# Attention scores computed in two passes, and the first layer's weighted sum moved into the attention stage

**Profile.** How to read it: one execution, slowest core, us unless ns; L and a number is a source line. 1 busy time by engine, 2 the same in 40 slices (tenths; PEclk the granted TensorE clock), 3 DMA queues, 4 the chain that set the end, 5 groups by cost and what they waited for, 6 DMA issues and landing times. The chain is left out here.

```text
span 3538.5 us, 36163 instructions
## 1 busy us (share of the span) xinstructions
PE 2806.9 (79%) x9283; PEld 1352.3 (38%) x9286; DVE 1508.7 (43%) x2889; ACT 868.9 (25%) x1673; POOL 1233.0 (35%) x1071
## 2 busy tenths in 40 slices
PE   5776855899997673057888887698599999999998
PEld 2332322544443331024444443443244444444454
DVE  4999998511110112445555554442123232223232
ACT  3534542100000000014555545200011111111111
POOL 2555554101110003443544443057333333333333
PEclk8989989799998887577999998799799999999999
DMA  4222223100002995802247200135766655666644
GB/s 145 72 66 65 68 60 94 68 19 2 0 0 95 357 350 156 184 5 74 60 126 200 61 1 1 37 147 199 227 139 140 148 111 126 157 153 142 140 92 70
DMA packets 265119, 385.22 MB, mean 109 GB/s; under 512 B 48386, under 2 KB 163587, under 8 KB 265026
## 3 DMA queue, kind: packets, MB, share of 16 engines
q1 hardware_dynamic: 206274, 233.49, 20.9%
q0 software_dynamic: 58752, 150.60, 18.9%
HBM read 245.50 MB, written 151.06 MB: 112 GB/s over the span
## 5 line engine op out<-in xcount | busy, mean ns | idle before, releaser
L1392 PE MATMUL e_psg<-e_wgu,e_xsT 128*128 x1280 | 592.0, 606 | 27.6 <-SPq L1238 15.2
L1271 POOL DMA_INDIRECT out_x<-e_yo,e_dest x160 | 253.0, 1581 | 647.6 <-DMA out_x<-e_yo,e_dest 514.5
L553 PE MATMUL ps_y<-hc,ident 128*128 128x512 f32 x512 | 267.2, 656 | 153.6 <-POOL hc L275 153.4
L275 POOL TENSOR_TENSOR hc<-hs,bcst 128x1024 f32<-128x1024 f32 x128 | 300.3, 2346 | 243.5 <-DVE ps_b L450 241.2
L723 POOL DMA_INDIRECT slots_in<-r_xn,scat x192 | 187.9, 979 | 436.8 <-DVE gath L830 324.2
L1392 PEld LDWEIGHTS e_psg<-e_wgu,e_xsT 128*128 128x128 f32 x1280 | 232.4, 191 | 271.5 <-issue 270.2
L1408 PE MATMUL e_pso<-e_wd,e_hT 128*128 x640 | 300.8, 592 | 0.7 <-DVE e_hT L1336 0.7
L1341 DVE TENSOR_TENSOR e_h<-e_psg,e_sg 128x256 f32<-128x256 f32 x160 | 67.9, 425 | 543.4 <-ACT e_sg L1301 543.4
L456 DVE TENSOR_TENSOR_SCAN hs<-dA,ps_b 128x1024 f32<-128x1024 f32 x128 | 292.6, 2286 | 16.2 <-ACT dA L373 11.8
L1663 POOL TENSOR_SCALAR a_p<-a_p,a_rm 128x496 f32<-128x496 f32 x256 | 169.3, 681 | 289.7 <-DVE a_rm L1976 289.7
L1301 ACT ACTIVATE e_sg<-e_psg 128x256 f32<-128x256 f32 x160 | 61.5, 384 | 676.2 <-PE e_psg L1392 676.2
(11 more groups left out here) (304 smaller groups left out, 3744.8 us busy)
## 6 DMA issues: line engine op xcount, KB each, us to landing
e_xs<-slots_in POOLq DMA_DIRECT2D x160, 272.0 KB, 5.1
slots_in<-zeros SPq DMA_DIRECT2D x160, 256.0 KB, 2.3
bcst<-bc_rows SPq DMA_DIRECT2D x128, 256.0 KB, 4.1
e_wd<-in_wd SPq DMA_DIRECT2D x64, 512.0 KB, 10.0
e_wg<-in_wg SPq DMA_DIRECT2D x16, 1408.0 KB, 8.7
e_wu<-in_wu SPq DMA_DIRECT2D x16, 1408.0 KB, 11.1
e_wgu<-in_wg SPq DMA_DIRECT2D x32, 512.0 KB, 6.1
e_wgu<-in_wu SPq DMA_DIRECT2D x32, 512.0 KB, 7.4
```

The source lines that it names most:

```text
L275: pool.tensor_tensor(hc[:, it % 2, half(h), :], hs[:, it % 2, half(h), :], bc(bcst[:, q, 1, :], 1, HB), ALU.mult).then_inc(sem["hc"], 1)
L553: i = pe.matmul(ps_y[:, t, :], c["ident"][:, :], hc[:, it % 2, t, :], start=False, stop=False, skip_group_check=True)
L1271: pool.indirect_dma_start(out[:, :], bass.IndirectOffsetOnAxis(dest[:, q, 0:1], 0), yo[:, q, :], None, bounds_check=T + P - 1, oob_is_err= ...
L1392: j = pe.matmul(ps_g[:, q % 2, :], xsT[:, q % 2, k, :], wgu[:, bass.ds(e % RING, 1), k, :], start=k == 0, stop=k == KH - 1)
```

**Old kernel.**

| what | value |
|---|---|
| median of the timed runs | 3538.95 us (3538.59 to 3548.74) |
| profiled execution | 3539.96 us, span 3538.5 us |
| TensorE (PE) busy | 2806.9 us, 79% of the span |
| VectorE (DVE) busy | 1508.7 us, 43% |
| ScalarE (ACT) busy | 868.9 us, 25% |
| GpSimd (POOL) busy | 1233.0 us, 35% |
| mean granted TensorE clock | 0.908 |

**Task.**

```python
x = x + _L0_xattn_ref(ctx_1024, _layernorm(x), ...)   # state-space scan
x = x + _L0_ffn_ref(_layernorm(x), ...)               # 32 experts, 4 for each token
x = x + _L1_xattn_ref(_layernorm(x), ctx_1024, ...)   # attention
x = x + _L1_ffn_ref(_layernorm(x), ...)               # 32 experts, 8 for each token

# the end of _L0_ffn_ref
y_pair = ye[sel, posc] * (w * valid)[:, None]
out = shared.at[tok].add(y_pair)

# _L1_xattn_ref; S2 + DCA = 496 + 16 context tokens
def _attn(q, k, v):
    s = jnp.einsum('bhqd,bhkd->bhqk', q, k) * SCALE
    p = jax.nn.softmax(s, axis=-1)
    return jnp.einsum('bhqk,bhkd->bhqd', p, v)
kv_dca = (y_dca @ Wkv_dca + bkv_dca).reshape(b, DCA, 2, H, HD)
k_dca, v_dca = _ln(kv_dca[:, :, 0], kn_dca_w, kn_dca_b), kv_dca[:, :, 1]
q = _ln((x @ Wq + bq).reshape(b, s1, H, HD), qn_w, qn_b)
k = _ln(k_main, kn_w, kn_b)                            # y_main @ Wk + bk, by head
ctx = _attn(qT, k.transpose(0, 2, 1, 3), v.transpose(0, 2, 1, 3))
ctx_dca = _attn(qT, k_dca.transpose(0, 2, 1, 3), v_dca.transpose(0, 2, 1, 3))
return (ctx + ctx_dca) @ Wo + bo
```

**Change tried.** The weighted-sum stage is removed. Its gathers (GpSimd) and additions (VectorE) stand inside attention, with 4 row buffers where there were 8: 16 for the first sequence in the prelude, one more beside each of its queries, the others between the units.

Scores are computed twice. A first pass, five units ahead (`LEAD`), has queries on partitions; VectorE takes maxima from two PSUM banks at a time. The negated maxima of a group are turned by TensorE (`turn_max`) and added to the turned queries (`shifted`). A second pass with keys on partitions gives shifted scores, from which ScalarE writes exponentials straight in the layout of the product with the values; the transposes, their copies and the normalisation of probabilities are gone. Row sums come from two additions on GpSimd for a group and eight products with ones (`total`); VectorE inverts and multiplies the product's result (`inverted`, `weighed`). The dca part has a product of its own (`weigh_d`), queries are multiplied by one more matrix (`mix_q`), the scaling of normalised heads moves from VectorE to GpSimd inside the loop, value biases are added to the result, and the dca keys of all sequences are made at once. Some constants of the routing stage are made in that stage.

```diff
-def combine_stage(nc, c, D, x, route):
...
+    LEAD = 5
...
+    pairs = [(1, i, z) for i in range(LEAD) for z in range(2)]
+    for i in range(NU):
+        pairs += [(2, i, z) for z in range(2)]
+        if i + LEAD < NU:
+            pairs += [(1, i + LEAD, z) for z in range(2)]
+    pair_no = {name: r for r, name in enumerate(pairs)}
...
+                def gather(count):
+                    for _ in range(count):
+                        n = asked[0]
+                        if n >= NB:
+                            pool.wait_ge(sem["used"], n - NB + 1)
+                        pool.indirect_dma_start(rows[:, n % NB, :], None, D["y0"][:, :],
+                                                bass.IndirectOffsetOnAxis(route["gath"][:, n // K0, n % K0:n % K0 + 1], 0))\
+                            .then_inc(got[n % NB], 16)
+                        asked[0] += 1
...
+                def head_norm(name):
                     h = head_no[name]
...
                         .then_inc(sem["rstd"], 1)
+                    pool.wait_ge(sem["rstd"], h + 1)
+                    pool.tensor_tensor(hd[:, h % HR, :, :], hd[:, h % HR, :, :], bc(hr[:, h % HR, :], 2, HD),
+                                       ALU.mult).then_inc(sem["hn"], 1)
...
-                def normalise(i):
...
+                def add_first(G):
+                    pool.wait_ge(sem["exp"], 2 * (TB * G + 2))
+                    if G > 0:
+                        landed(pool, ("SUM", (G - 1) // NG, (G - 1) % NG))
+                    pool.tensor_tensor(acc[:, :, :], pt[:, (TB * G) % SLOTS, :, :], pt[:, (TB * G + 1) % SLOTS, :, :], ALU.add)\
+                        .then_inc(sem["add"], 1)
+
+                def add_second(G):
+                    pool.wait_ge(sem["exp"], 2 * (TB * G + 3))
+                    pool.wait_ge(sem["add"], G + 1)
+                    pool.tensor_tensor(acc[:, :, :], acc[:, :, :], pt[:, (TB * G + 2) % SLOTS, :, :], ALU.add)\
+                        .then_inc(sem["acc"], 1)
...
-                def exponential(i, hh):
...
-                def turned(i, hh):
...
+                def exponentials(i):
+                    top = keys_in(i % TB)
+                    if i >= SLOTS:
+                        G = (i - SLOTS) // TB
+                        landed(act, ("PV", G // NG, G % NG))
+                    for z in range(2):
+                        at = pair_bank(2, i, z)
+                        act.wait_ge(sem["s2"], HG * i + 2 * z + 2)
+                        act.activation(pt[0:top, i % SLOTS, 2 * z:2 * z + 2, :], ps[0:top, at:at + 2, :], ACT.Exp)\
+                           .then_inc(sem["exp"], 1)
...
+                def gathered(count):
+                    for _ in range(count):
+                        n = summed[0]
+                        t, k = n // K0, n % K0
+                        dve.wait_ge(got[n % NB], 16 * (n // NB + 1))
+                        if k > 0:
+                            dve.wait_ge(sem["used"], n)
+                        xt = x[:, t, :]
+                        dve.scalar_tensor_tensor(out=xt, in0=rows[:, n % NB, :], scalar=route["wsel"][:, t, k:k + 1], in1=xt,
+                                                 op0=ALU.mult, op1=ALU.add).then_inc(sem["used"], 1)
+                        summed[0] += 1
...
+                def inverted(b, g):
+                    G = NG * b + g
+                    taken(dve, ("SUM", b, g))
+                    dve.reciprocal(rec[:, :], rec[:, :]).then_inc(sem["recip"], 1)
+
+                def weighed(b, g):
+                    name = ("PV", b, g)
+                    G = NG * b + g
+                    landed(dve, name)
+                    dve.wait_ge(sem["recip"], G + 1)
+                    emptied(dve.tensor_tensor(rec[:, :], ps[:, bank(name), :], rec[:, :], ALU.mult), name)
...
+                        landed(dve, ("WO", b - 2, TB - 1))
+                    emptied(dve.scalar_tensor_tensor(out=oT[:, b % 2, g, :], in0=ps[:, bank(name), :], scalar=bv[:, g:g + 1],
+                                                     in1=rec[:, :], op0=ALU.add, op1=ALU.add), name)
...
-                def maximum(i, hh):
...
-                def invert(i):
...
+                def shifted(b, g):
+                    name = ("AT", b, g)
+                    G = NG * b + g
+                    landed(dve, name)
+                    q = qT[:, G % 3, :]
+                    emptied(dve.scalar_tensor_tensor(out=q, in0=ps[:, bank(name), :], scalar=1.0 / HD, in1=q,
+                                                     op0=ALU.mult, op1=ALU.add), name)
+
+                def maxima(i):
+                    if i >= NU:
+                        return
+                    if i >= 8 and i % TB == 0:
+                        G = i // TB - 2
+                        landed(dve, ("AT", G // NG, G % NG))
+                    for z in range(2):
+                        at = pair_bank(1, i, z)
+                        dve.wait_ge(sem["s1"], HG * i + 2 * z + 2)
+                        dve.tensor_reduce(nm[:, i % 8, 2 * z:2 * z + 2], ps[:, at:at + 2, 0:S2], AX_X, ALU.max, negate=True)\
+                           .then_inc(sem["max"], 1)
+
+                dve.wait_ge(sem["kin"], 16 * 2)
...
+                def mix_q(b, g):
+                    name = ("M", b, g)
+                    at = room(name)
...
+                    done(pe.matmul(ps[:, at, :], mix[:, :], rawq[:, g, :], start=True, stop=True), name)
+
+                def turn_max(b, g):
+                    name = ("AT", b, g)
+                    at = room(name)
+                    G = NG * b + g
+                    pe.wait_ge(sem["max"], 2 * TB * (G + 1))
+                    for j in range(TB):
+                        for hh in range(HG):
+                            i = pe.matmul(ps[hh * HD:(hh + 1) * HD, at, j * P:(j + 1) * P],
+                                          nm[:, (TB * G + j) % 8, hh:hh + 1].to_broadcast([P, HD]), ident[:, :],
+                                          start=True, stop=True, skip_group_check=True, tile_position=(0, hh * HD))
...
+                def scores(i):
+                    if i >= NU:
+                        return
+                    b, g, j = i // NQ, i % NQ // TB, i % TB
...
+                    for z in range(2):
+                        vacant(1, i, z)
+                        for hh in (2 * z, 2 * z + 1):
+                            strip = slice(hh * HD, (hh + 1) * HD)
+                            pe.matmul(ps[:, pair_bank(1, i, z) + hh % 2, 0:S2], qT[strip, (i // TB) % 3, j * P:(j + 1) * P],
+                                      kT[strip, b % 2, g, 0:S2], start=True, stop=True).then_inc(sem["s1"], 1)
+
+                def vacant(which, i, z):
+                    r = pair_no[which, i, z]
+                    if r >= 3:
+                        kind, u, y = pairs[r - 3]
+                        pe.wait_ge(sem["max"] if kind == 1 else sem["exp"], 2 * u + y + 1)
+
+                def shifted_scores(i):
+                    b, g, a = i // NQ, i % NQ // TB, i % TB
+                    if a == 0:
+                        taken(pe, ("AT", b, g))
+                    for z in range(2):
+                        vacant(2, i, z)
+                        for hh in (2 * z, 2 * z + 1):
+                            strip = slice(hh * HD, (hh + 1) * HD)
+                            pe.matmul(ps[0:keys_in(a), pair_bank(2, i, z) + hh % 2, :],
+                                      kT[strip, b % 2, g, a * P:a * P + keys_in(a)], qT[strip, (i // TB) % 3, :],
+                                      start=True, stop=True).then_inc(sem["s2"], 1)
...
+                def total(b, g):
+                    name = ("SUM", b, g)
+                    at = room(name)
+                    G = NG * b + g
+                    pe.wait_ge(sem["acc"], G + 1)
+                    pe.wait_ge(sem["exp"], 2 * TB * (G + 1))
+                    for part in range(2):
+                        for hh in range(HG):
+                            if part == 0:
+                                w, src = one[:, :], acc[:, hh, :]
+                            else:
+                                w, src = one[0:KT, :], pt[0:KT, (TB * G + TB - 1) % SLOTS, hh, :]
+                            m = pe.matmul(ps[hh * HD:(hh + 1) * HD, at, :], w, src, start=part == 0, stop=part == 1,
+                                          skip_group_check=True, tile_position=(0, hh * HD))
+                    done(m, name)
 
...
-                    pe.matmul(ps[:, at, :], dv[:, b, g, :], pdT[:, g % 2, :], start=True, stop=False, skip_group_check=True)
...
+                def weigh_d(b, g):
+                    name = ("DC", b, g)
+                    at = room(name)
...
+                    taken(pe, ("PD", b, g))
+                    done(pe.matmul(ps[:, at, :], dv[half, b // 2, g, :], pdT[half, (NG * b + g) % 2, :], start=True, stop=True), name)
...
-                def turn(i, hh):
...
+                    shifted_scores(i)
...
```

(244 more changed lines are left out.)

878 lines of the change are left out of this document (372 added, 506 removed), and 3 rows, old and new, of the table order.

**Forecast.** TensorE was taken as the loop's nearest bound, busy 120 of some 148 us per sequence. From 3539 us, 105 for the removed stage and 60 for idle time gave 3374; predicted 3370, range 3300 to 3445.

**Effect.** The edit saved 3.4% of the run time.

The changed kernel takes 3419.86 us (median of 8 runs, 3416.25 to 3429.3) against 3539.17 us in the same session: ratio 0.966, interval 0.9643 to 0.9677, about 120 us less. The profiled execution has a span of 3408.9 us.

The account below looks back on a forecast made before the run.

Parts of the forecast that it names:

- Faster: Whole kernel: predicted faster than before with chance 0.95, within 0.3% 0.02, slower 0.03.
- The stage is worth about 105 us: Weighted-sum stage: removing its 115.5 us saves about 105, its gathers and additions moving into attention's prelude and loop.
- The prelude loses about 10 us in sum: Attention's prelude: lengthened by 16 gathers and five score units, shortened by making DCA keys once; 105 of 115.5 us saved.
- TensorE's work stays about the same: Attention loop: 168.6 us of transposes go, second scores, row sums, turned maxima and mixing come; net about zero.
- its idle time in the loop shrinks by 60 us: Attention loop: two passes with a lead of five recover half to two thirds of TensorE's idle time, 15 us per sequence.
- second scores: Attention loop, TensorE: the second set of scores adds about 79 us, against 77.0 for the first set.
- mixing: Attention loop, TensorE: 16 mixing products of about 0.9 us each add 15 us.
- the turning of the maxima: Attention loop, TensorE: 256 short products at 0.165 us each add about 42 us.
- The way to a slower kernel: Attention loop: non-overlapping scores (77 us more per set) and doubled maxima turning (42) give about 3570 us; slower: chance 0.03.
- VectorE too full: Follow-up rival on the loop: any 45 us taken from VectorE gives 15 us or more; no chance given.

**Why the prediction was right in direction and range, and wrong in its terms.**

The main cause: of the 120 us, about 87 come from the new attention with its two score passes, and about 34 from moving the weighted sum out of its stage and into that attention. With the stage put back and the new attention kept, the kernel took 3454.2 us (0.9755 of the time before, the changed kernel 0.966). The other order, the weighted sum moved into the old attention, was not run.

- **Faster, 3300 to 3445 us, likeliest 3370.** Measured 3419.9. The gain was 120 us for 169 forecast. That it fell in the range is partly luck: with the 34 to 44 us that the stage was worth in place of 105, the forecast's sum gives 3435 to 3445, the upper end of the range, and 16 us that the new attention saved in the prelude, not priced by themselves, made up for some of it.
- **The stage is worth about 105 us, its gathers and additions hiding in attention.** This step failed. Attention does start 110.8 us earlier, but the prelude gives 22 us back and the loop 45 (44.7 us longer than with the stage put back); some 44 us are left in the profiled executions, 34 in the timed runs. The step read the busy share of VectorE and GpSimd, under 60%, as room (and counted 48 additions in the loop; 44 stand there). VectorE works in order, and TensorE's next scores wait for the maxima behind the inserted additions: in the loop TensorE waited 30.6 us for maxima, and 6.2 with the stage put back. One stretch shows VectorE waiting 5.6 us for gathered rows, then three additions of 6.3 us, and TensorE idle for 5.3 us. Of the 45 us, 33.5 are TensorE's idle time, and 11.2 are the same matrix products lasting longer at a mean granted clock of 0.94 in place of 0.98. When VectorE still awaited the rows but did not add, the loop fell from 567.9 to 541.5 us, so more than half of the 45 us is the additions; the rest stays with the gathers, and how they cost it is only in part known.
- **The prelude loses about 10 us in sum (105 us counted for a stage of 115.5).** It did (133.8 against 127.6 us, and up to 138.7 in other runs), but as a gain and a larger loss: 16 us saved by the new attention's prelude, 22 to 27 lost to 16 additions on its path, 12 of whose gathers waited for the four buffers.
- **TensorE's work stays about the same, and its idle time in the loop shrinks by 60 us.** Right, but only without the weighted sum in it: with the stage put back TensorE was busy 479.7 of 523.2 us against 484.1 of 587.0, so the idle time fell from 103 to 43.5 us. The waits of 46.1 us for the normalised probabilities and 40.8 for the exponentials are gone; whether the lead of five units or the lost transposes did it was not tried apart. Single terms were off and balanced: second scores 103 us for 79, mixing 22 for 15, the turning of the maxima 19 for 42. In the whole change idle time was 77 us and the loop gained only 19.
- **The way to a slower kernel, scores in pairs that no longer overlap.** It did not come: the first pass took 82.7 us for 77.0, the second 103.4, not 77 more for each.
- **What stood in the way besides.** GpSimd's additions for the row sums cost the loop 31 us (537.2 us when they were left out), 18 with the weighted sum outside; the timed runs without them were 43 and 35 us shorter. While they run, some VectorE instructions whose operands are all in SBUF last longer: additions of 752 ns up to 8.7 us, an instruction of 128x4 elements 3.58 us. Without them TensorE's waits for VectorE's maxima, and for banks that VectorE empties, were 28.4 us shorter, and it waited little for the row sums themselves (3.4 us). So it is likely that nearly all of the 31 us are lost in this way, but no run kept GpSimd's work and took the hold away; cutting it in four pieces gained about 14 us by the medians, with intervals that nearly touch, and 12 in the loop.
- **VectorE too full?** No: with 44 us less VectorE work from a shortened inversion the loop stayed at 567 us.

**What to carry to other kernels.**

Work moved into the idle time of an in-order engine is free only where nobody waits for what stands behind it there: price it by what is released next, not by the engine's busy share. When two changes are timed together, time one alone; here a total within range hid that one part was worth a third of its price, while the other shortened the loop about as forecast (64 us for 60) and saved 16 in the prelude besides. A prefetch runs no further ahead than its buffers: with four of them, 4 of the 16 gathers of the prelude ran ahead of the additions.

**What the runs showed of the hardware.**

GpSimd held VectorE up more than expected. With GpSimd at work, VectorE additions and products of two SBUF tensors and small scalings in SBUF were lengthened, in the worst cases until GpSimd paused, over several of its instructions: 9.06 us for a 0.75 us addition (with GpSimd's work in pieces), 4.50 for a 1.22 us product, 3.58 for a 0.17 us scaling. Not every VectorE instruction on SBUF was: reductions and inversions kept their length, and so did reductions from PSUM (1.18 us in every run). One stretch of the changed kernel shows both sides, three VectorE instructions beside one GpSimd addition:

```profile
1689.19 1.22 DVE L2032 TENSOR_REDUCE a_md<-a_sd 128x64 f32<-128x1024 f32 x1 [0.15 <-DVE a_hd L1964]
...
1689.95 4.51 POOL L1664 TENSOR_TENSOR a_acc<-a_pt 128x2048 f32<-128x2048 f32 x1
...
1690.45 0.55 DVE L2034 RECIPROCAL a_md<-a_md 128x64 f32<-128x64 f32 x1
1691.04 4.50 DVE L2036 TENSOR_TENSOR a_sd<-a_sd,a_md 128x1024 f32<-128x1024 f32 x1
```

The reduction and the inversion last as long as without GpSimd's additions (1.22 and 0.55 us); the product ends 1.08 us after GpSimd does. The Trainium skill, "Advanced Engine Details and Errata", section "VectorE Performance Modes", says that GpSimd instructions and two-port VectorE instructions block each other; the lengthened 128x4 instruction, with one tensor operand, would agree with it if it ran in such a mode, which no row shows.

With less idle time of TensorE in the loop its mean granted clock was higher too: 0.92 of 2.4 GHz before, 0.94 after, 0.98 with the stage put back, 0.99 without GpSimd's additions as well. TensorE's busy time in the loop, for as many products, was lower with it: 491.0 us in the changed kernel, 479.7 and 474.2 in the last two.
